# Gathers of a graph layer: the bound taken off 32 of 36 per tile, unused places of the other four given an index out of range

## The chip, the cores and the metric

The kernel runs on one core of a Trainium2 chip. The metric is the time on the device in microseconds (us) of one execution, as the median of three runs. Engines are named as in the profile: PE (TensorE matmuls), PEld (its weight loads), DVE (VectorE), ACT (ScalarE), POOL (GpSimd), SP (SyncE).

## The reference

One layer over 6250 nodes with 256 features and 206,250 directed edges that are sorted by destination. Each edge has one of 16 relations. What matters here is the first of its three parts, a sum over edges by destination and relation:

```
xn = _layernorm(x, axis=-1)
xw = jnp.einsum('nd,rdh->nrh', x, W_rel)
messages = xw[src, edge_type]
agg = jax.ops.segment_sum(messages, dst, num_segments=NUM_NODES)
out = agg + x @ W_self + bias
...
x = x + _L0_gnn_ref(xn, edge_index, edge_type_16, ...) + _L0_mix_ref(xn[None], ...)[0]
x = x + _L0_ffn_ref(_layernorm(x, axis=-1)[None], ...)[0]
```

The other two parts are a mixing layer (query, key, value with normalised squares) and a feed-forward layer with four experts of which two are taken.

## The kernel before

The nodes stand in 49 tiles of 128, and each tile has two half tiles of 64 nodes, 98 half tiles in all. A half tile's edges lie next to each other, since they are sorted by destination. It gets 2304 places (`CAP`), 18 blocks (`BLOCKS`) of 128, which begin at its first edge. It has fewer edges than places: with these inputs 2105 on the mean, 2235 at the most, so the last places of a half tile hold edges of the next one. They are gathered too, and a key that fits no node of the half tile makes them count for nothing.

**Start.** The normalised rows are written to a table in DRAM, 1 KB for each node (a high and a low f16 part). Beside that the edges are found: POOL fetches 2304 sources, destinations and types for each of the 98 half tiles, one half tile to a partition (`src_g`, `dst_g`, `typ_g`, line 465). DVE subtracts the half tile's first node (`rel`, line 809), ACT turns the sources to floats (`srcf_g`, line 600), PE transposes 18 blocks of sources and 18 blocks of keys (`turn`, line 1206), and ACT and DVE copy them to `idx_t` and `key_t` (lines 606 and 838). So in `idx_t` each block is one column of 128 indices. Between these steps DVE, ACT and POOL go on normalising seven chunks of nodes (`ln_dve`, `ln_act`, `ln_pool`).

**Loop.** For each tile POOL issues 36 indirect DMAs (`TB`, line 495). Each reads 128 rows of the table, one for each partition, by a column of `idx_now`, into one of 36 slots of `ring`. Six gathers share a semaphore (`RB`), so PE waits for six at a time. Each gather is given a bound, `own.shape[0] - 1`, which all indices keep. In the middle of a tile POOL copies the next tile's indices (line 479). DVE builds a one-hot matrix from the keys for each block (line 913), and PE multiplies the slot by it (line 1271) into PSUM, from where ACT and DVE take a high and a low part (lines 629 and 932). Then PE multiplies the sums by the relations' weights (lines 1285 to 1293). A slot is gathered anew once PE has used it in the tile before (`blocks_used`).

In the first 17 tiles the steps of the mixing layer stand between the blocks, in the other 32 those of the feed-forward layer, three steps of each for two or for one tile, by tables of places. The order of the work on each engine is written out; there is no scheduler. SP issues the loads and stores.

Of the kernel before, what the change touches and what calls it, by code (L numbers as in the profile page):

```python
# [14 lines left out]
P = 128  # L15
# [8 lines left out]
GN = 64  # L24
GT = P // GN
NG = T * GT
PAIRS = GN * R
DEG = E / N
BLOCKS = 18
CAP = BLOCKS * P  # L30
TB = GT * BLOCKS
# [21 lines left out]
AHEAD = 8  # L53
MSLOT = TB // MS
PSLOT = 2 * TB // PS

# [36 lines left out]
def build(nc, x, src, dst, etype, w_rel, w_self, g_bias, w_qkv, b_qkv, w_out, b_out, s_w1, s_b1,  # L95
# [3 lines left out]
    with ctx:  # L99
        def sb(name, shape, dt=F32):  # L100
            return ctx.enter_context(nc.sbuf_tensor(name, shape, dt))

        def sem(name):
            return ctx.enter_context(nc.semaphore(name))
# [50 lines left out]
        ring = sb("ring", [P, TB, 2 * D], F16)  # L155
# [24 lines left out]
        def chunk(flat, width):  # L180
# [8 lines left out]
        wr_f = wr[:, :, :, :, :].rearrange("p a b c d -> p (a b c d)").bitcast(F32)  # L189
        src_g, dst_g, typ_g = (wr_f[0:NG, j * CAP:(j + 1) * CAP].bitcast(I32) for j in range(3))  # L190
        key_g, srcf_g = (wr_f[0:NG, j * CAP:(j + 1) * CAP] for j in (3, 4))
        wstage = (work[:, 12:12 + RH, :], work[:, 12 + RH:12 + 2 * RH, :])
        st = sb("st", [P, CH, 6])
        mv = sb("mv", [P, CH, 2])
# [32 lines left out]
        names = """search_in consts_in x_in0 x_in1 weights_in mixing_in bias_in rel_in0 rel_in1 pad_made edges_pad  # L227
            rows_in next_in ln_done sd_ready xn_ready hi_ready lo_ready tab_out0 tab_out1 rf_ready rf_wide
            row_ready row_got start_ready edges_got edges_kf srcf_ready turned turned_k turned_s prep_dve
            prep_act rel_lo mixw_pe idx_ready keys_ready hot_ready blocks_used hi_done lo_done w_done xg_in  # L230
            u_half u_ready u_out bias_parts batches bad_ready flag_sum flag_ready gp_clear gp_in0 gp_in1 gp_in2
            gp_key gp_wide gp_made gp_got gp_sum gp_new gp_out gp_row_in gp_row_made gp_row_out gp_done dve_g
            m_qtc m_q_out m_qt m_q2 m_q4 m_nb m_q2n m_sum m_in m_turned m_xnt m_xnt_out m_k m_k2 m_k2n m_k4
# [3 lines left out]
        s = {n: sem(n) for n in names}  # L237
# [201 lines left out]
        def _(pool):  # L439
# [4 lines left out]
            pool.memset(bad[:, :], 0.0).then_inc(s["idx_ready"], 1)  # L444
            pool.memset(gate[:, :], 1.0).then_inc(s["idx_ready"], 1)
            pool.memset(eps_ln[:, :], EPS_LN).then_inc(s["idx_ready"], 1)

            def ln_pool(n, buf):

                c = 2 * n + buf  # L450
                pool.wait_ge(s["hi_ready"], c + 1)
                pool.tensor_tensor(tabc[buf][:, :, D:2 * D], xnc[buf], tabc[buf][:, :, 0:D], ALU.subtract)\
                    .then_inc(s["lo_ready"], 1)
# [5 lines left out]
                                    bounds_check=ROWS - 1, oob_is_err=False).then_inc(s["row_got"], 16)  # L459
# [4 lines left out]
            for full, own in ((dst_p, dst_g), (src_p, src_g), (typ_p, typ_g)):  # L464
# [3 lines left out]
                                        bounds_check=E, oob_is_err=False).then_inc(s["edges_got"], 16)  # L468
# [8 lines left out]
            def indices(t, parity):  # L477

                pool.tensor_copy(idx_now[:, parity, :],
                                 idx_t[:, bass.ds(GT * t, GT), :].rearrange("p g b -> p (g b)"))\  # L480
                    .then_inc(s["idx_ready"], 1)

            def gather(t, parity, own):

                pool.wait_ge(s["idx_ready"], t + 7)
                for b in range(TB):
                    if b == BLOCKS:
                        if not isinstance(t, int) or t:
                            for r in range(TB // RB):
                                pool.wait_ge(got[r], t * (RB * 16))  # L490
                        indices(t + 1, 1 - parity)
                    if b % RB == 0 and (not isinstance(t, int) or t):
                        pool.wait_ge(s["blocks_used"], (t - 1) * TB + b + RB)
                        pool.sem_inc(s["batches"], 1)
                    pool.indirect_dma_start(ring[:, b, :], None, own,  # L495
                                            bass.IndirectOffsetOnAxis(ap=idx_now[:, parity, b:b + 1], axis=0),
                                            bounds_check=own.shape[0] - 1, oob_is_err=False)\
                        .then_inc(got[b // RB], 16)

            def gather_all(own):  # L500
                indices(0, 0)
                gather(0, 0, own)
                with pool.Fori(0, T // 2) as k:
                    gather(2 * k + 1, 1, own)
                    gather(2 * k + 2, 0, own)
# [3 lines left out]
            with pool.If(general > 0):  # L509
# [5 lines left out]
                with pool.Fori(0, NEB) as k:  # L515
                    for j, full in enumerate((src_p, dst_p, typ_p)):
# [6 lines left out]
                                            bounds_check=NP - 1, oob_is_err=False).then_inc(s["gp_got"], 16)  # L523
                    pool.indirect_dma_start(gp_was, None, sums_d[:, :],
                                            bass.IndirectOffsetOnAxis(ap=gp_i[:, 3:4], axis=0),
                                            bounds_check=NG * PAIRS - 1, oob_is_err=False).then_inc(s["gp_got"], 16)
# [4 lines left out]
                                            None, bounds_check=NG * PAIRS - 1, oob_is_err=False)\  # L531
# [30 lines left out]
        def _(act):  # L562
# [161 lines left out]
            def g_and_p(t, half, p0, at=ACT_AT):  # L724
                for b in range(TB):
                    slot = half * TB + b
                    for k, a in enumerate(at[slot // PSLOT]):
                        if slot % PSLOT == a:
                            p_act(p0 + slot // PSLOT, STEPS[k])
                    if b % BLOCKS == LAST0:  # L730
# [14 lines left out]
        def _(dve):  # L745
            chain = {"n": 0}

            def link(ins):

                chain["n"] += 1  # L750
                ins.then_inc(s["dve_c"], 1)
                dve.wait_ge(s["dve_c"], chain["n"])


            def ln_dve(n, buf):
                c = 2 * n + buf
                last = isinstance(n, int) and c == NC_P - 1
                dve.wait_ge(x_in[buf], (n + 1 + last) * 16)
                K = 2 * CH + 1
                base = c * K  # L760
                for j in range(CH):
                    dve.bn_stats(st[:, j, :], xc[buf][:, j, :]).then_inc(s["dve_p"], 1)
                dve.wait_ge(s["dve_p"], base + CH)
                dve.memset(carrier[:, :], 0.0)
                for j in range(CH):
                    dve.bn_aggr(mv[:, j, :], st[:, j, :]).then_inc(s["dve_p"], 1)
                dve.wait_ge(s["dve_p"], base + 2 * CH)
                dve.nop().then_inc(s["ln_done"], 1)
                dve.wait_ge(s["sd_ready"], c + 2)
                dve.reciprocal(rstd[:, :], rstd[:, :]).then_inc(s["dve_p"], 1)  # L770
                dve.wait_ge(s["dve_p"], base + 2 * CH + 1)
                if not isinstance(n, int) or n:
                    dve.wait_ge(s["lo_ready"], c - 1)
                for j in range(CH):
                    ins = dve.tensor_scalar(xnc[buf][:, j, :], xc[buf][:, j, :], mv[:, j, 0:1], rstd[:, j:j + 1],
                                            ALU.subtract, ALU.mult)
                ins.then_inc(s["xn_ready"], 1)
# [30 lines left out]
            rel = dst_g.bitcast(F32)  # L808
# [8 lines left out]
            link(dve.tensor_reduce(bad[0:NG, 1:2], gate[0:NG, 0:2 * BLOCKS], AX.X, ALU.add))  # L817

            link(dve.tensor_scalar(bad[0:NG, 2:3], rel[:, CAP - 1:CAP], float(GN), None, ALU.is_lt))
            ln_dve(2, 0)  # L820

            dve.wait_ge(s["xn_ready"], NC_P - 2)
# [114 lines left out]
            def u_part(t):  # L937
                dve.wait_ge(s["w_done"], t + 1)
                if not isinstance(t, int) or t:
                    dve.wait_ge(s["u_out"], t * 16)  # L940
                dve.scalar_tensor_tensor(u_g[:, :], GB[:, D:2 * D], 0.0, x_g[:, :], ALU.max, ALU.add)\  # L941
                    .then_inc(s["u_half"], 1)
                dve.wait_ge(s["u_half"], t + 1)
                dve.tensor_tensor(u_g[:, :], u_g[:, :], GB[:, 0:D], ALU.add).then_inc(s["u_ready"], 1)
# [223 lines left out]
            def g_and_p(t, half, p0, at=DVE_AT, u_late=True):  # L1168
                for b in range(TB):
                    slot = half * TB + b  # L1170
                    next_hot(t, b)
                    if b == U_AT and u_late:
                        u_part(t - 1)
                    for k, a in enumerate(at[slot // PSLOT]):
                        if slot % PSLOT == a:
                            p_dve(p0 + slot // PSLOT, STEPS[k])
                    if b % BLOCKS == LAST0 + 1:
# [17 lines left out]
        def _(pe):  # L1195
# [7 lines left out]
            def turn(k, source, bank):  # L1203
                for j in range(min(4, BLOCKS - 4 * k)):
                    b = 4 * k + j
                    last = nc.tensor.transpose(bank[:, j * P:j * P + NG], source[:, b * P:(b + 1) * P],
                                               ident[0:NG, 0:NG])
                last.then_inc(s["turned"], 1)

            pe.wait_ge(s["srcf_ready"], 1)  # L1210
            for k in range(5):
                turn(k, srcf_g, banks[k])
            pe.wait_ge(s["edges_kf"], 1)
            for k in range(5):
# [287 lines left out]
```

## Time and profile before

| what | value |
|---|---|
| median of three runs | 2501.25 us (2501.07 to 2501.67) |
| the profiled execution | 2497.64 us |
| its span in the trace | 2496.1 us |
| PE busy, POOL busy, DVE busy | 80%, 74%, 51% of the span |
| granted TensorE clock, mean | 0.922 of full speed |

The busy shares are means over a start of about 105 us without gathers, 49 tiles, and an end of some 50 us in which the last tile is finished. On POOL a gather counts as busy for the time that the profile gives the instruction, not until its rows have landed. Idle time stands in the profile with what ended it; "issue" means that no wait on another engine ended it.

### The profile page before, as it was taken

How to read it: one execution, taken by the hardware profiler on the slowest of the kernel's cores; microseconds unless marked ns; L12 is line 12 of the kernel's file. 1: busy time of each engine (PE TensorE's matmuls, PEld its weight loads, DVE VectorE, ACT ScalarE, POOL GpSimd, SP SyncE). 2: the span in 40 equal slices, each digit the busy share in tenths (PEclk: the TensorE clock that was granted, in tenths of full speed). 3: DMA queues.
4: the chain of work that ended last, by engine and by line, in shares of the span. 5: the costliest groups of instructions: out<-in, count | busy, mean ns of one | idle time of the engine just before them, and what ended most of it. 6: DMA issues, size and time to landing. Idle time of an engine off the chain costs nothing.

```text
span 2496.1 us, 52957 instructions
## 1 busy us (share of the span) xinstructions
PE 1997.9 (80%) x17028; PEld 1614.8 (65%) x17028; DVE 1264.7 (51%) x4513; ACT 682.3 (27%) x1708; POOL 1842.0 (74%) x1836
## 2 busy tenths in 40 slices
PE   0267788778778778988889888898998898888896
PEld 0255566556556557767767776776776777776775
DVE  5665545544654554454454454454454454454453
ACT  1322212222221222322232232232232232232232
POOL 2477777777777777777777777777777777777771
PEclk9879889999999999999998999998999998999997
DMA  8644444444444444444443444443444443443441
GB/s 252 203 135 134 129 124 134 135 126 126 138 126 125 137 129 120 130 119 116 129 120 114 130 119 115 122 126 116 120 128 115 120 128 116 118 130 114 119 126 26
DMA packets 171598, 317.81 MB, mean 127 GB/s; under 512 B 38444, under 2 KB 113967, under 8 KB 171147
## 3 DMA queue, kind: packets, MB, share of 16 engines
q0 software_dynamic: 85184, 234.68, 33.5%
q1 hardware_dynamic: 84664, 81.19, 10.3%
q10 hardware_dynamic: 1638, 0.84, 0.1%
q14 instruction: 89, 0.73, 0.1%
q8 instruction: 23, 0.38, 0.1%
HBM read 284.60 MB, written 34.46 MB: 128 GB/s over the span
## 4 chain that ended last, share of the span: by engine, by line
PE 39%; POOL 35%; issue 12%; DMA 8%; DVE 4%; POOLq 1%; ACT 1%; DVEq 0%; SPq 0%; ACTq 0%
POOL ring L495 34%; PE bank L1290 11%; PE bank L1271 9%; DMA ring<-table,idx_now 5%; PE bank L1293 5%; PE bank L1285 3%; PE bank L1407 1%; PE bank L1432 1%; PE bank L1421 1%; PE bank L1416 1%; POOLq L495 1%; PE bank L1424 1%; PE bank L1402 1%; PE bank L1386 1%; DMA work<-L_gnn_W_rel 1%
## 5 line engine op out<-in xcount | busy, mean ns | idle before, releaser
L495 POOL DMA_INDIRECT ring<-table,idx_now x1764 | 1798.8, 1020 | 531.2 <-issue 491.4
L1271 PE MATMUL bank<-hot,ring 128*128 128x192 f16 (+9 forms) x8232 | 776.0, 249 | 338.6 <-DMA ring<-table,idx_now 299.3
L1271 PEld LDWEIGHTS bank<-hot,ring 128*128 128x128 f16 x8232 | 640.7, 102 | 451.2 <-issue 233.3
L913 DVE TENSOR_SCALAR hot<-iota,key_now,hot_v 128x128 f16<-128x128 f16 (+5 forms) x1772 | 518.6, 350 | 52.8 <-PE bank L1271 31.1
L1290 PE MATMUL bank<-wr,s_hi 128*128 128x256 f16 x3136 | 368.4, 277 | 0.0
L1290 PEld LDWEIGHTS bank<-wr,s_hi 128*128 128x128 f16 x3136 | 313.1, 100 | 55.9 <-issue 9.3
L932 DVE SCALAR_TENSOR_TENSOR s_lo<-s_hi,bank 128x512 f16<-128x512 f16 x392 | 250.2, 678 | 63.6 <-ACT s_hi L629 63.5
L629 ACT ACTIVATE s_hi<-bank 128x512 f16<-128x512 f32 x392 | 211.7, 592 | 198.2 <-PE bank L1271 190.3
L1293 PE MATMUL bank<-wr,s_lo 128*128 128x256 f16 x1568 | 187.2, 273 | 0.0
L1293 PEld LDWEIGHTS bank<-wr,s_lo 128*128 128x128 f16 x1568 | 153.4, 98 | 17.7
L941 DVE SCALAR_TENSOR_TENSOR u_g<-bank,x_g 128x256 f32<-128x256 f32 x49 | 20.7, 422 | 265.2 <-PE bank L1293 265.2
L964 DVE SCALAR_TENSOR_TENSOR work<-work,bank 128x256 f16<-128x256 f16 x49 | 20.4, 417 | 263.0 <-ACT work L639 263.0
L717 ACT ACTIVATE work<-bank,b_col 128x128 f32<-128x128 f32 x49 | 18.0, 367 | 422.0 <-PE bank L1424 422.0
L1159 DVE TENSOR_TENSOR work<-work,bank 128x256 f32<-128x256 f32 x49 | 20.7, 422 | 188.0 <-ACT work L719 188.0
L639 ACT ACTIVATE work<-bank 128x256 f16<-128x256 f32 x49 | 18.8, 383 | 330.0 <-PE bank L1304 328.5
L1407 PE MATMUL bank<-work,ew 128*128 128x128 f32 x784 | 101.0, 285 | 0.0
L1407 PEld LDWEIGHTS bank<-work,ew 128*128 128x128 f32 x784 | 97.3, 202 | 0.0
L1285 PE MATMUL bank<-wown,xnt_g 128*128 128x512 f16 x294 | 92.4, 462 | 0.0
L696 ACT ACTIVATE work<-bank 128x256 f32<-128x256 f32 x49 | 18.8, 383 | 228.4 <-PE bank L1392 228.4
L692 ACT ACTIVATE stat<-stat,eps_ln 128x1 f32<-128x1 f32 x49 | 14.4, 294 | 222.6 <-DVE stat L1118 203.0
L1313 PE MATMUL bank<-wkq,work 128*128 128x512 f16 x294 | 73.5, 387 | 0.0
L709 ACT ACT_TABLE_LOAD x49 | 62.9, 1283 | 0.9
(203 smaller groups left out, 2022.7 us busy)
## 6 DMA issues: line engine op xcount, KB each, us to landing
ring<-table,idx_now POOLq DMA_INDIRECT x1764
work<-table SPq DMA_DIRECT2D x49, 128.0 KB
xnt_d<-work SPq DMA_DIRECT2D x49, 128.0 KB
xnt_g<-xnt_d SPq DMA_DIRECT2D x49, 128.0 KB
q2nt_d<-work SPq DMA_DIRECT2D x49, 128.0 KB
work<-q2nt_d SPq DMA_DIRECT2D x49, 128.0 KB
x_g<-x SPq DMA_DIRECT2D x48, 128.0 KB
u_d<-u_g SPq DMA_DIRECT2D x48, 128.0 KB
```

The lines of the kernel that those rows point to most:

```text
L495: pool.indirect_dma_start(ring[:, b, :], None, own, bass.IndirectOffsetOnAxis(ap=idx_now[:, parity, b:b + 1], axis=0), bounds_check=own.sh ...
L629: act.activation(s_hi[:, h, :, n0:n0 + BANK_N], banks[2 * q + h][:, :].rearrange("p (n r) -> p r n", r=R), ACT.Copy, scale=1.0 / SCALE).th ...
L709: act.activation(gate[:, 4:8], gate[:, 0:4], ACT.Exp, bias=stat[:, 8:9], accum_out=stat[:, 9:10]).then_inc(s["p_exp"], 1)
L913: dve.tensor_scalar(hot[:, b % OH, 0:w], iota16[:, lo * R:hi * R], key_now[:, b:b + 1], hot_v[:, b % BLOCKS:b % BLOCKS + 1], ALU.is_equal, ...
L932: dve.scalar_tensor_tensor(s_lo[:, h, :, n0:n0 + BANK_N], s_hi[:, h, :, n0:n0 + BANK_N], -SCALE, banks[2 * q + h][:, :].rearrange("p (n r) ...
L1271: last = mm(banks[2 * q + h][:, (l - q * BANK_N) * R:(r - q * BANK_N) * R], ring[:, b, part * D + h * P:part * D + (h + 1) * P], hot[:, b ...
L1285: mm(GB[:, :], xnt_g[:, part, h, :], wown16[:, w, h, :], start=False, stop=False)
L1290: mm(GB[:, D:2 * D], s_hi[:, h, r, :], wr[:, w, h, r, :], start=False, stop=False)
L1293: last = mm(GB[:, D:2 * D], s_lo[:, h, r, :], wr[:, 2, h, r, :], start=False, stop=(h == H - 1 and r == R - 1))
L1313: last = mm(B5[:, :], xnt_m[:, part * D + h * P:part * D + (h + 1) * P], wkq16[:, w, h, :], start=False, stop=(h == H - 1 and w == 2))
L1386: last = mm(B5[:, 0:D], q2nt_p[:, h * P:(h + 1) * P], m1[:, h, :], start=(h == 0), stop=(h == H - 1))
L1407: last = mm(B5[:, j * P:(j + 1) * P], ew1[:, h, j, :], xn2t[:, h * P:(h + 1) * P], start=(h == 0), stop=(h == H - 1))
```

## The change

Of the 18 gathers of a half tile 16 lose their bound. The last two, blocks 16 and 17 (`SKIP_FROM` is 16), keep it. In the start DVE makes a mask of the last 256 places whose destination is not below the half tile's end, as 0 or 2^20 (`NOWHERE`), and adds it to the source indices, so these places get an index far out of range, and the gather passes them over. PE's transposes of blocks 16 to 19 wait for that (`far_ready`). With these inputs 18,697 of the 225,792 places become such ones: 65 of 128 in block 16 and 126 of 128 in block 17 on the mean, and in 88 of 98 half tiles all of block 17. POOL sets the last two slots of the ring to zero at the very start, because they may now keep what lay there before.

```diff
+SKIP_FROM = BLOCKS - 2
+NOWHERE = float(2 ** 20)
...
+        far_g = wr_f[0:NG, 5 * CAP:5 * CAP + CAP - SKIP_FROM * P]
...
+            pool.memset(ring[:, TB - 2:TB, :], 0.0)
...
                     pool.indirect_dma_start(ring[:, b, :], None, own,
                                             bass.IndirectOffsetOnAxis(ap=idx_now[:, parity, b:b + 1], axis=0),
-                                            bounds_check=own.shape[0] - 1, oob_is_err=False)\
+                                            bounds_check=own.shape[0] - 1 if b % BLOCKS >= SKIP_FROM else None,
+                                            oob_is_err=False)\
                         .then_inc(got[b // RB], 16)
...
             link(dve.tensor_scalar(bad[0:NG, 2:3], rel[:, CAP - 1:CAP], float(GN), None, ALU.is_lt))
+
+            link(dve.tensor_scalar(far_g, rel[:, SKIP_FROM * P:CAP], float(GN), NOWHERE, ALU.is_ge, ALU.mult))
+            dve.wait_ge(s["srcf_ready"], 1)
+            dve.tensor_tensor(srcf_g[:, SKIP_FROM * P:CAP], srcf_g[:, SKIP_FROM * P:CAP], far_g, ALU.add)\
+                .then_inc(s["far_ready"], 1)
             ln_dve(2, 0)
...
             for k in range(5):
+                if 4 * k + 4 > SKIP_FROM:
+                    pe.wait_ge(s["far_ready"], 1)
                 turn(k, srcf_g, banks[k])
```

On DVE, in the start, after the checks of the edges and ahead of the fifth chunk's statistics, the changed kernel has these rows (line numbers are those of the changed kernel; `wr` is the weight tile whose space the edge lists use, `bad` holds the checks):

```order
L820 TENSOR_TENSOR gate<-wr,group_c 98x18 [waits dve_c]
L822 TENSOR_REDUCE bad<-gate 98x1 [waits dve_c]
L824 TENSOR_SCALAR bad<-wr 98x1 [waits dve_c]
L826 TENSOR_SCALAR wr<-wr 98x256 [waits dve_c]
L828 TENSOR_TENSOR wr<-wr 98x256 [waits srcf_ready,dve_c]
L767 BN_STATS st<-ring 128x6 [waits x_in0]
L767 BN_STATS st<-ring 128x6 x6
```

Lines 826 and 828 are new and stand ahead of everything that DVE does later in the start. On PE, in the same place, the transposes of the sources are cut after the 16th block by a wait:

```order
L1210 MATMUL bank<-ident,rfb 98x125 [waits rf_ready,search_in]
L1216 MATMUL bank<-ident,wr 128x98 [waits srcf_ready]
L1216 MATMUL bank<-ident,wr 128x98 x15
L1216 MATMUL bank<-ident,wr 128x98 [waits far_ready]
L1216 MATMUL bank<-ident,wr 128x98
L1216 MATMUL bank<-ident,wr 128x98 [waits edges_kf]
L1216 MATMUL bank<-ident,wr 128x98 x11
```

Before, the 18 transposes of the sources followed each other after `srcf_ready`. The order of all gathers and of everything in the loop is as it was.

## Rows read from the trace of the kernel before

**Rows 1.** The page's parts 1 and 3: busy time by engine; POOL's DMA queue.

```profile
PE 1997.9 (80%) x17028; PEld 1614.8 (65%) x17028; DVE 1264.7 (51%) x4513; ACT 682.3 (27%) x1708; POOL 1842.0 (74%) x1836
...
q0 software_dynamic: 85184, 234.68, 33.5%
```

**Rows 2.** POOL's instructions by line: count | busy, mean ns | idle before, what ended it.

```profile
L495 POOL DMA_INDIRECT ring<-table,idx_now x1764 | 1798.8, 1020 | 531.2 <-issue 491.4 <-PE bank L1271 27.4 <-DMA ring<-table,idx_now 11.6
...
L465 POOL DMA_INDIRECT wr<-dst_p,ei x1 | 1.1, 1053 | 1.0 <-DVE ei L801 1.0
L465 POOL DMA_INDIRECT wr<-typ_p,ei x1 | 1.0, 1035 | 0.3 <-issue 0.3
L465 POOL DMA_INDIRECT wr<-src_p,ei x1 | 1.0, 1021 | 0.3 <-issue 0.3
```

**Rows 3.** Line 495 alone: durations min/median/max in ns, first and last start.

```profile
L495 POOLq MOVE  x1764: 29/29/41, 104.4 to 2428.4; - x196
L495 POOL DMA_INDIRECT ring<-table,idx_now x1764: 1002/1006/2057, 105.2 to 2444.5; - x196
```

**Rows 4.** PE's waits over the span: total us, times, longest.

```profile
PE bank L1271 <- DMA ring<-table,idx_now: 299.3, 102, 9.5
...
PE bank L1271 <- DVE hot L913: 39.2, 22, 3.5
PE bank L1310 <- DVE work L964: 31.0, 45, 1.3
```

**Rows 5.** PE's waits for gathers, first in 150 to 950 us, then in 950 to 2440 us.

```profile
PE bank L1271 <- DMA ring<-table,idx_now: 114.1, 42, 5.2
PE bank L1271 <- DMA ring<-table,idx_now: 153.4, 54, 5.2
```

**Rows 6.** Busy time in the same two stretches: PE, PEld, DVE, ACT, POOL, clock, DMA, GB/s.

```profile
150.00:950.00 800.00, 628.59 (x5248) 474.55 (x5246) 405.46 (x1400) 190.64 (x623) 620.55 (x613) 0.93 0.45 130
950.00:2440.00 1490.00, 1302.56 (x11381) 1088.73 (x11378) 747.14 (x2797) 439.50 (x1016) 1149.09 (x1166) 0.93 0.42 121
```

**Rows 7.** Line 495 alone, 977.75 to 978.05 us: start of a move, start of a gather.

```profile
L495 POOLq MOVE  x1: 29/29/29, 977.9 to 977.9; - x1
L495 POOL DMA_INDIRECT ring<-table,idx_now x1: 1007/1007/1007, 978.0 to 978.0; - x1
```

**Rows 8.** POOL's timeline at a batch's start and at an index copy: start, us, idle before.

```profile
976.70 1.01 POOL L495 DMA_INDIRECT ring<-table,idx_now  x1 [0.30 <-issue]
978.01 1.01 POOL L495 DMA_INDIRECT ring<-table,idx_now  x1 [0.30 <-PE bank L1271]
979.32 1.00 POOL L495 DMA_INDIRECT ring<-table,idx_now  x1 [0.30 <-issue]
...
1001.30 0.23 POOL L479 COPY idx_now<-idx_t 128x36 int32 x1
1001.70 1.03 POOL L495 DMA_INDIRECT ring<-table,idx_now  x1 [0.17 <-issue]
```

**Rows 9.** Timeline of the start, where the change adds work and behind it.

```profile
62.33 2.12 ACT L600 ACTIVATE wr<-wr 98x2304 f32<-98x2304 int32 x1 [0.85 <-issue]
66.64 0.15 DVE L819 TENSOR_SCALAR bad<-wr 98x1 f32<-98x1 f32 x1
66.83 2.38 DVE L762 BATCH_NORM_STATS2 st<-ring 128x6 f32<-128x256 f32 x7
81.94 3.40 ACT L606 ACTIVATE idx_t<-bank 128x392 int32<-128x392 f32 x5
93.43 0.38 SPq L274 DMA_DIRECT2D table<-ring  x1
105.20 1.14 POOL L495 DMA_INDIRECT ring<-table,idx_now  x1 [0.88 <-POOL idx_now L479]
```

**Rows 10.** Timeline: DVE work on 256 columns, a memset of 2 KB a partition, POOL's first wait.

```profile
1013.32 0.41 DVE L1122 TENSOR_SCALAR work<-work,stat 128x256 f32<-128x256 f32 x1
1002.30 0.42 DVE L944 TENSOR_TENSOR u_g<-u_g,bank 128x256 f32<-128x256 f32 x1
1.14 0.53 POOL L441 MEMSET zeros<- 128x512 f32 x1
23.42 1.18 POOL L456 DMA_INDIRECT wr<-dst,ei  x1 [21.45 <-issue]
```

More of the change, by code:

```diff
@@ L229, in build @@
             row_ready row_got start_ready edges_got edges_kf srcf_ready turned turned_k turned_s prep_dve
-            prep_act rel_lo mixw_pe idx_ready keys_ready hot_ready blocks_used hi_done lo_done w_done xg_in
+            prep_act rel_lo mixw_pe idx_ready keys_ready far_ready hot_ready blocks_used hi_done lo_done w_done xg_in
             u_half u_ready u_out bias_parts batches bad_ready flag_sum flag_ready gp_clear gp_in0 gp_in1 gp_in2
```

## The prediction

> **What bounds the kernel now.** I began with the busy shares, in which PE leads with 80% and POOL has 74% [rows 1], and they mislead. The view by line shows why: POOL's 1764 gathers are busy for 1798.8 us, and the idle time in front of them, 531.2 us, is ended by nothing but "issue" for 491.4 us of it [rows 2]. Busy and idle together are 2330 us, and the gathers run from 105.2 to 2444.5 us, which is 2339 us [rows 3]. So POOL does one gather after the other from the first to the last, at 2339 / 1763 = 1.327 us each or 47.8 us for a tile's 36, and waits for nobody. The short pauses of 0.30 us that stand between the gathers in the timeline [rows 8] belong to its own pace.
>
> The waits of PE say the same from the other side. It waited 299.3 us for gathered rows, more than for all else in the loop: the next two are 39.2 and 31.0 us [rows 4]. By stage: 114.1 us of 800 in the mixing stage and 153.4 us of 1490 in the feed-forward stage [rows 5]. A tile takes some 48 us, so that is 6.8 and 5.0 us for a tile. POOL sets the pace, and PE stands 5 to 7 us a tile behind it. A nanosecond on every gather is 1.76 us of the whole, 0.07%, up to the point where PE takes over.
>
> **The change part by part.** The sum is made against the profiled execution, 2497.64 us, of which 2496.1 is its span; the median of the runs shown is 3.6 us above that, and I add these at the end. Within 0.2%, 5 us, this kernel's times can't be told apart.
>
> *The register move.* With a bound, each gather is preceded by a 29 ns move on POOL's queue, 1764 of them [rows 3]; the changed program keeps 196. I cost it at nothing. In front of a batch of six the move starts at 977.9 us and the gather at 978.0, the gather before having ended at 976.70 + 1.01 = 977.71, so there it comes some 0.2 us into the pause [rows 7, 8]; the pause is 0.30 us, the same as at the next gathers. After the copy of indices the pause is 0.17 us, with a bound as everywhere. So the move hides in a pause that is made by something else. If it did not hide, it would be 1568 x 0.029 = 45 us.
>
> *The gather without a bound.* 32 a tile, 1568 in all; none is in the trace. Least gain: nothing, if the check costs nothing. I found no reason for a loss, since the instruction is asked to do less, but no row excludes one either; I leave that to the last rival. Most: what PE has to give, 299 us, since beyond that POOL is not the bound; 299 / 1568 is 0.19 us a gather. In between I reason from what one gather does for each of 128 indices: read it, compare it, scale it, add a base, write the source side and the destination side of a transfer. If all of the median 1006 ns went by indices and these six steps cost the same, the compare would be 168 ns (an estimate). But the three gathers of the start have 98 indices and not 128, also with a bound, and take 1053, 1035 and 1021 ns [rows 2]: 23% fewer indices, no less time. So much of the microsecond does not go by the number of indices. I take 50 ns, a third of that estimate, and keep both ends. 1568 x 0.050 = 78 us.
>
> *The four gathers that pass places over.* 196 in all; 18,697 / 196 = 95 of 128 places are passed over on the mean. If the time went by the places that are fetched, each would save 95/128 of 1006 ns, 750 ns or 147 us together. By the gathers of 98 indices the saving is nothing. I take a fifth of the upper end, 150 ns: 196 x 0.15 = 29 us. That a gather without rows lands sooner is worth little: POOL's pace does not hang on the landing. Nor does the saved traffic count: the gathers' queue uses 33.5% of the DMA engines [rows 1].
>
> The Trainium skill speaks against both gains: "DMA: Bandwidth & Descriptors", section "Anatomy of one DMA — SWDGE (gpsimd) path", has the generation of descriptors as small, and says that many can be emitted before the incremental cost shows. By that rule neither the compares nor the places passed over would count and the time would be the one before, 2502 us; the gathers of 98 indices, at 1.02 to 1.05 us, agree with it, and nothing in this trace contradicts it. It is the first rival below.
>
> *The start.* Two new DVE instructions on 98x256 floats stand ahead of the fifth chunk's statistics, which begin at 66.83 us, right after line 819 [rows 9]. The nearest rows are 0.41 and 0.42 us for 128x256 [rows 10]; with a semaphore's turn, 0.9 us. The lists they need are there: ACT ends line 600 at 64.45 us. Everything that DVE does behind them moves by this amount: the chunks, then the last store of the table, issued at 93.43, then the first gather at 105.20 [rows 9]. So it counts in full, +0.9 us. PE's wait for `far_ready` holds the last two source transposes and the 18 key transposes behind them to about 67.7 us; ACT takes their results only at 81.94 us, so that is hidden with 10 us to spare. POOL's memset covers 2 KB a partition like one of 0.53 us and lies in front of a wait of 21.45 us [rows 10]: nothing.
>
> *The sum.* 2497.6 - 78 - 29 + 1 = 2391, and with the 3.6 us 2395 us, 4.2% below before. It asks 2.2 us a tile of PE's 5 to 7 us of waits, so nearly all of it should arrive. What is late next stays POOL, at about 1.26 us a gather; PE's clock, 0.93 in both stages [rows 6], may rise a little as PE waits less.
>
> **The rivals.**
>
> *Nothing changes.* The bound is free, the count of places is free, as the rule of the skill above has it. For it: the three gathers of 98 indices, and the move hidden in the pause. Against it: it needs both durations to stay within 3 ns, since 5 us over 1764 gathers is no more. 2501.25 + 0.9 = 2502 us. 0.13.
>
> *PE becomes the bound.* The check is a large part of the 1.006 us, 0.19 us or more. Then PE's 299.3 us of waits go, the waits for DVE and ACT [rows 4] stay or grow: 2501 - 299 = 2202, and some ten us of new waits make it 2215 us. For it: a gather's 1002 to 1006 ns are so even [rows 3] that a fixed loop makes them, and what is in that loop I don't know. Against it: 98 indices are not faster than 128. 0.14.
>
> *Passing over costs more than it saves.* The place is POOL, blocks 16 and 17. An index out of range may take a longer way than one in range, 95 times in such a gather. Nothing in the trace shows one. The longest gather of the trace took 2057 ns [rows 3]; at that price the 196 cost 196 x 1.05 = 206 us more, so 2501 + 206 - 78 + 1 = 2630 us, and 2708 without a gain on the others. It decides from 78 / 196 = 0.40 us a gather on if the others gain 50 ns each, and from 5 / 196 = 0.03 us if they gain nothing. 0.22.
>
> *An index out of range is still a transfer.* If a place passed over gets a stand-in, the 29 us fall away and the rest stays: 2395 + 29 = 2424 us. This is inside the forecast's own range.
>
> **How the numbers follow.** The forecast, with the stand-in case in it, gets 0.51 and by itself reaches from 2316 (0.1 us on each gather without a bound, 0.15 us on the four) to 2486 us (10 ns and nothing). With the first rival 0.13, the second 0.14 and the third 0.22 that makes faster 0.65, same 0.13, slower 0.22. The range goes down to the second rival, 2215 us, and up past the first to 2530 us, where the passing over costs 0.15 us a gather and the check was free; what it leaves out is the dear part of the third rival, about 0.16, and a little below 2215.
>
> **What would show it.** The gathers of the 32 plain blocks and those of the last two blocks should be told apart by duration: 0.95 us and 0.85 us on the mean by my forecast, 1.006 us for both by the first rival, below 0.82 by the second, above 1.4 us for the last two blocks by the third. The pause of 0.30 us should stay, with 196 moves left; if it shrinks by 29 ns or more the move was not hidden. PE's wait for gathered rows should fall from 299 to some 200 us; if it is near nothing and the waits for line 913 grow, PE has become the bound. The packets of POOL's queue should fall from 85,184 if places passed over make no transfer. The first gather should start near 106.1 us. The forecast is wrong if the gathers' durations don't move or if the last two blocks get longer.

## The result, and the profile after

The changed kernel took 2422.78 us (median of four runs, 2419.92 to 2425.53) where the kernel before took 2501.16 us: a ratio of 0.9687, 95% interval 0.9671 to 0.9704. That is 78 us less, of 106 forecast. The profiled execution has a span of 2421.6 us, 74.5 us less than before.

POOL's gathers by line, as in [rows 2], then line 499 alone, as in [rows 3] (line 499 is line 495 of before):

```profile
L499 POOL DMA_INDIRECT ring<-table,idx_now x1764 | 1725.9, 978 | 530.9 <-issue 496.5 <-PE bank L1283 19.6 <-DMA ring<-table,idx_now 14.3
```

```profile
L499 POOL DMA_INDIRECT ring<-table,idx_now x1764: 952/957/1973, 105.7 to 2372.1; - x196
L499 POOLq MOVE  x196: 29/29/41, 112.6 to 2356.6; - x196
```

The mean gather went from 1020 to 978 ns. POOL's time in gathers fell from 1798.8 to 1725.9 us, and these 72.9 us are nearly all of the span's difference. The idle time in front of the gathers is what it was, 530.9 for 531.2 us, though 1568 of the 1764 moves are gone. POOL still works without a stop from 105.7 to 2372.1 us.

The timeline of POOL around a half tile's end shows the kinds of gather apart; the two at 1016.51 and 1017.83 are blocks 16 and 17, with the bound:

```profile
1013.99 0.96 POOL L499 DMA_INDIRECT ring<-table,idx_now  x1 [0.30 <-issue]
1015.25 0.96 POOL L499 DMA_INDIRECT ring<-table,idx_now  x1 [0.30 <-issue]
1016.51 1.02 POOL L499 DMA_INDIRECT ring<-table,idx_now  x1 [0.30 <-issue]
1017.83 1.01 POOL L499 DMA_INDIRECT ring<-table,idx_now  x1 [0.30 <-issue]
1018.85 0.22 POOL L483 COPY idx_now<-idx_t 128x36 int32 x1
1019.24 1.00 POOL L499 DMA_INDIRECT ring<-table,idx_now  x1 [0.17 <-issue]
1020.54 0.97 POOL L499 DMA_INDIRECT ring<-table,idx_now  x1 [0.30 <-issue]
1021.82 0.96 POOL L499 DMA_INDIRECT ring<-table,idx_now  x1 [0.30 <-issue]
```

A plain gather fell from 1.006 to 0.957 us. Blocks 16 and 17 did not fall: 1.02 and 1.01 us, a little above the 1.006 of before (by the medians of the trace's records 1018 ns each). And the two gathers behind them are longer than plain ones, 0.97 at 1020.54, and 1.00 at 1019.24, which comes after the copy of indices (a gather there took 1.03 before, [rows 8]). The experiments come back to this.

The page's line on small packets, before:

```profile
DMA packets 171598, 317.81 MB, mean 127 GB/s; under 512 B 38444, under 2 KB 113967, under 8 KB 171147
```

and after, with the line on POOL's queue:

```profile
DMA packets 171597, 298.73 MB, mean 123 GB/s; under 512 B 43084, under 2 KB 118632, under 8 KB 171147
...
q0 software_dynamic: 85184, 215.61, 32.0%
```

The queue moved 234.68 - 215.61 = 19.07 MB less, in the same 85,184 packets as in [rows 1]. Over 18,697 places passed over that is 1020 bytes each of the 1024 of a row: 4 bytes for each of them were still moved. The packets of the trace say the same place by place. 4640 more of them are under 512 bytes: these have 16 bytes each, where the queue's packets of four rows have 4096. Another 67 have 1036, 2056 or 3076 bytes, which is three, two or one of the four rows passed over (25, 20 and 22 packets), and 4 x 4640 + 3 x 25 + 2 x 20 + 22 is just 18,697. So a place passed over is not left out of the transfer, it is a very small one.

PE's waits, as in [rows 4] (line 1283 is line 1271 of before, 923 is 913):

```profile
PE bank L1283 <- DMA ring<-table,idx_now: 255.7, 98, 9.0
...
PE bank L1283 <- DVE hot L923: 10.5, 10, 2.5
```

PE waits 44 us less for rows and 29 us less for one-hots. It still stands behind POOL, 5 us a tile. In the start, where [rows 9] has line 819 and behind it the fifth chunk's statistics, there are now:

```profile
66.63 0.15 DVE L824 TENSOR_SCALAR bad<-wr 98x1 f32<-98x1 f32 x1
66.81 0.29 DVE L826 TENSOR_SCALAR wr<-wr 98x256 f32<-98x256 f32 x1
67.14 0.42 DVE L828 TENSOR_TENSOR wr<-wr 98x256 f32<-98x256 f32 x1
67.48 2.38 DVE L767 BATCH_NORM_STATS2 st<-ring 128x6 f32<-128x256 f32 x7
67.62 2.55 PE L1216 MATMUL bank<-ident,wr 98*128 98x98 f32 x14 [0.46 <-DVE wr L828]
105.73 1.42 POOL L499 DMA_INDIRECT ring<-table,idx_now  x1 [0.55 <-POOL idx_now L483]
```

The statistics begin 0.65 us later than before, and the first gather 0.53 us later.

### The profile page after: what moved, and what is told of

Its sections match the earlier page's. It is cut to its first block and busy times, and to the rows that moved or that the text cites. A ratio compares the mean times of both kernels' runs of the same rounds, so it can differ in the third digit from the quotient of the medians.

```text
span 2421.6 us, 51392 instructions
## 1 busy us (share of the span) xinstructions
PE 1982.2 (82%) x17028; PEld 1605.8 (66%) x17028; DVE 1263.6 (52%) x4515; ACT 682.9 (28%) x1708; POOL 1769.6 (73%) x1837
## 3 DMA queue, kind: packets, MB, share of 16 engines
q0 software_dynamic: 85184, 215.61, 32.0%
## 5 line engine op out<-in xcount | busy, mean ns | idle before, releaser
L499 POOL DMA_INDIRECT ring<-table,idx_now x1764 | 1725.9, 978 | 530.9 <-issue 496.5
L1283 PE MATMUL bank<-hot,ring 128*128 128x192 f16 (+9 forms) x8232 | 760.2, 247 | 270.8 <-DMA ring<-table,idx_now 255.7
L1283 PEld LDWEIGHTS bank<-hot,ring 128*128 128x128 f16 x8232 | 631.4, 101 | 375.2 <-issue 171.2
L923 DVE TENSOR_SCALAR hot<-iota,key_now,hot_v 128x128 f16<-128x128 f16 (+5 forms) x1772 | 512.6, 347 | 35.9 <-PE bank L1283 19.2
L714 ACT ACT_TABLE_LOAD x49 | 62.9, 1283 | 0.9
```

Source lines behind the costliest of these rows:

```text
L499: pool.indirect_dma_start(ring[:, b, :], None, own, bass.IndirectOffsetOnAxis(ap=idx_now[:, parity, b:b + 1], axis=0), bounds_check=own.sh ...
L714: act.activation(gate[:, 4:8], gate[:, 0:4], ACT.Exp, bias=stat[:, 8:9], accum_out=stat[:, 9:10]).then_inc(s["p_exp"], 1)
L923: dve.tensor_scalar(hot[:, b % OH, 0:w], iota16[:, lo * R:hi * R], key_now[:, b:b + 1], hot_v[:, b % BLOCKS:b % BLOCKS + 1], ALU.is_equal, ...
L1283: last = mm(banks[2 * q + h][:, (l - q * BANK_N) * R:(r - q * BANK_N) * R], ring[:, b, part * D + h * P:part * D + (h + 1) * P], hot[:, b ...
```

## The experiments

Theory 1: the gain is the check of the bound, some 50 ns a gather, and the passing over brings nothing. Rival A: the gain is the smaller traffic. Rival B: the gain is the move of the bound into a register. Beyond that the two odd facts above were open: why blocks 16 and 17 are dearer than before, and why two gathers behind them are.

| run | time, us | ratio to before, 95% interval |
|---|---|---|
| no bound at all, all places fetched | 2404.01 | 0.9613 (0.9600 to 0.9626) |
| bound on all, unused places out of range | 2498.24 | 0.9992 (0.9983 to 1.0002) |
| the changed kernel, all indices in range | 2418.28 | 0.9676 (0.9663 to 0.9690) |
| no bound, block 17 with 64 places | 2399.39 | 0.9598 (0.9585 to 0.9611) |
| the changed kernel again | 2419.74 | 0.9670 (0.9654 to 0.9685) |
| bound held in a register | 2500.58 | 0.9997 (0.9987 to 1.0006) |
| bound on the last six of 18 | 2437.66 | 0.9746 (0.9727 to 0.9764) |
| bound on all, block 17 with 64 places | 2494.23 | 0.9972 (0.9959 to 0.9985) |

The first four were measured together, beside the kernel before with a median of 2499.78 us, the last four together beside it with 2502.41 us.

**No bound at all.** The kernel before, with this edit alone:

```diff
-                                            bounds_check=own.shape[0] - 1, oob_is_err=False)\
+                                            bounds_check=None, oob_is_err=False)\
```

> The kernel before with the bound off on all 36 gathers of a tile, and nothing else changed: all 2304 places are fetched. Theory 1 (the check itself is what the gathers were rid of, 49 ns each): all gathers near 957 ns, 1764 x 0.049 = 86 us less than before, 2415 us, so a few us below the changed kernel. Rival A (the 19 MB less of gathered rows made the gain, the bound is free): as before, 2501 us, gathers at 1006 ns.

```profile
L495 POOL DMA_INDIRECT ring<-table,idx_now x1764: 949/953/1973, 104.9 to 2352.3; - x196
...
q0 software_dynamic: 85184, 234.68, 34.1%
```

953 ns for 1006, all bytes moved, and 96 us gained where theory 1 said 86. Rival A is out. The whole of the change's gain, and more, is in this one edit.

**Bound on all, unused places out of range.** The changed kernel, with the bound put back:

```diff
-                                            bounds_check=own.shape[0] - 1 if b % BLOCKS >= SKIP_FROM else None,
+                                            bounds_check=own.shape[0] - 1,
```

> The changed kernel with the bound put back on all 36 gathers; the unused places still get an index out of range. Theory 1: gathers of the first 16 blocks back at 1006 ns, no gain, 2501 to 2506 us. Rival A (less traffic is the gain): near the changed kernel, 2423 us.

```profile
L499 POOL DMA_INDIRECT ring<-table,idx_now x1764: 1002/1006/1973, 105.9 to 2447.7; - x196
...
q0 software_dynamic: 85184, 215.61, 30.4%
```

The 19 MB are saved here as well, and the time is that of before. The median and the shortest gather are too, although a ninth of the gathers pass over most of their places; by the medians of the records, blocks 16 and 17 take 1006 ns like the others. So passing over costs POOL nothing and brings it nothing.

**The changed kernel with all indices in range.**

```diff
-NOWHERE = float(2 ** 20)
+NOWHERE = 0.0
```

> The changed kernel with 0 added in place of 2^20: the last two blocks keep their bound, and no index is out of range. Theory 1a (the 12 ns that blocks 16 and 17 lie above 1006, and the 13 ns of the two gathers behind them, come from places out of range): 1006 and 957 ns here, 196 x 0.025 = 5 us less than the changed kernel, 2418 us. Theory 1b (they come from gathers of two kinds standing next to each other): 1018 and 970 ns as in the changed kernel, 2423 us, and the bytes of POOL's queue back at 234.7 MB.

POOL's timeline at the same place as above, blocks 16 and 17 at 1014.02 and 1015.34:

```profile
1012.77 0.95 POOL L499 DMA_INDIRECT ring<-table,idx_now  x1 [0.30 <-issue]
1014.02 1.01 POOL L499 DMA_INDIRECT ring<-table,idx_now  x1 [0.30 <-issue]
1015.34 1.01 POOL L499 DMA_INDIRECT ring<-table,idx_now  x1 [0.30 <-issue]
1016.35 0.23 POOL L483 COPY idx_now<-idx_t 128x36 int32 x1
1016.74 1.00 POOL L499 DMA_INDIRECT ring<-table,idx_now  x1 [0.17 <-issue]
1018.04 0.97 POOL L499 DMA_INDIRECT ring<-table,idx_now  x1 [0.30 <-issue]
1019.31 0.95 POOL L499 DMA_INDIRECT ring<-table,idx_now  x1 [0.30 <-issue]
```

The pattern stays without a single index out of range: 1.01, 1.01, 0.97 behind them, 0.95 else. The rounded rows can't tell 1.01 from the 1006 ns of before; the medians of the records by block can: 1015 ns for blocks 16 and 17, 967 for blocks 0 and 1 of a tile's first half, 953 for the other plain ones, where the changed kernel's first profile has 1018, 970 and 957. So theory 1b, not 1a: it comes from the two kinds of gather next to each other. But the time, 2418.28 us, is where 1a had put it, and all gathers are some 4 ns shorter than in the changed kernel's first profile. That has nothing to do with the indices, as the next run shows.

**The changed kernel again.**

> The changed kernel once more, beside the next three on one chip. In the run with 0 for 2^20 the plain gathers took 953 ns, in the changed kernel 957. If places out of range make every gather 4 ns dearer, 957 again and about 2422 us; if that was the chip or the day, 953 and about 2418 us.

```profile
L499 POOL DMA_INDIRECT ring<-table,idx_now x1764: 949/953/2011, 106.7 to 2368.2; - x196
```

953 ns here, and the ratio 0.9670 meets the 0.9676 of the run with all indices in range well inside both intervals. By block the medians are 1015, 967 and 953 ns as there. So the 4 ns are nothing of the kernel's; what made them stays open.

**Bound held in a register.** The kernel before, with its bound moved once ahead of the loop:

```diff
-                                            bounds_check=own.shape[0] - 1, oob_is_err=False)\
+                                            bounds_check=bound, oob_is_err=False)\
...
+                bound = pool.to_reg(own.shape[0] - 1)
                 indices(0, 0)
-                gather(0, 0, own)
+                gather(0, 0, own, bound)
...
```

> The kernel before with its bound put into a register once, so that the 1764 moves are gone and the bound is not. Theory 1 (the check costs, the move is hidden in the pause): 1006 ns, pauses of 305 ns, 2500 us. Rival B (the gain of the change is the move): 1764 x 0.029 = 51 us less or more, 2449 us or below, and shorter pauses.

```profile
L495 POOL DMA_INDIRECT ring<-table,idx_now x1764 | 1801.3, 1021 | 530.7 <-issue 496.5 <-PE bank L1272 20.5 <-DMA ring<-table,idx_now 13.4
```

```profile
L495 POOL DMA_INDIRECT ring<-table,idx_now x1764: 1002/1006/2022, 105.5 to 2447.3; - x196
```

No move is left on the gathers' line, the gathers are as long as before and so are the pauses, 530.7 us in all. Rival B is out.

**Bound on the last six of 18.** The kernel before, with this edit; every index is in range:

```diff
-                                            bounds_check=own.shape[0] - 1, oob_is_err=False)\
+                                            bounds_check=own.shape[0] - 1 if b % BLOCKS >= BLOCKS - 6 else None,
+                                            oob_is_err=False)\
```

> The kernel before with the bound kept on the last six gathers of each half tile and taken off the other twelve; every index is in range. Theory 1b' (two gathers behind each change of kind cost 9 to 14 ns more): blocks 12 and 13 near 1015, 14 to 17 at 1006, 0 and 1 near 967, the rest at 953 ns. Rival (every bounded gather in a program of both kinds costs 1015): all six at 1015 ns. Time by either: the run without a bound plus 12 x 49 x 0.053 = 31 us and 3 to 5 us, about 2439 us.

POOL's timeline from the last gather without a bound, over the six with one, to the next half tile:

```profile
1013.56 0.95 POOL L495 DMA_INDIRECT ring<-table,idx_now  x1 [0.31 <-issue]
1014.82 1.02 POOL L495 DMA_INDIRECT ring<-table,idx_now  x1 [0.30 <-issue]
1016.14 1.01 POOL L495 DMA_INDIRECT ring<-table,idx_now  x1 [0.30 <-issue]
1017.46 1.01 POOL L495 DMA_INDIRECT ring<-table,idx_now  x1 [0.30 <-issue]
1018.77 1.01 POOL L495 DMA_INDIRECT ring<-table,idx_now  x1 [0.30 <-issue]
1020.09 1.00 POOL L495 DMA_INDIRECT ring<-table,idx_now  x1 [0.30 <-issue]
1021.39 1.01 POOL L495 DMA_INDIRECT ring<-table,idx_now  x1 [0.30 <-issue]
1022.39 0.23 POOL L479 COPY idx_now<-idx_t 128x36 int32 x1
1022.79 1.00 POOL L495 DMA_INDIRECT ring<-table,idx_now  x1 [0.17 <-issue]
1024.09 0.97 POOL L495 DMA_INDIRECT ring<-table,idx_now  x1 [0.30 <-issue]
1025.36 0.95 POOL L495 DMA_INDIRECT ring<-table,idx_now  x1 [0.30 <-issue]
```

The rounded rows differ little, so here are the medians of the trace's records by block, over 98 half tiles: blocks 12 and 13 take 1015 ns, 14 to 17 take 1006 as in the kernel before, blocks 0 and 1 of the first half 967, all plain ones 953. It is the two gathers behind a change of kind, on either side, that cost more: 9 ns with a bound, 14 ns without. The time, 2437.66 us, is the forecast's 2439.

**64 places in block 17, without a bound and with one.** No half tile has an edge behind the 59th place there. Each is the kernel with (or without) a bound on all gathers, and this edit:

```diff
+            pool.memset(ring[:, TB - 1:TB, :], 0.0)
...
-                    pool.indirect_dma_start(ring[:, b, :], None, own,
-                                            bass.IndirectOffsetOnAxis(ap=idx_now[:, parity, b:b + 1], axis=0),
+                    n = P // 2 if b % BLOCKS == BLOCKS - 1 else P
+                    pool.indirect_dma_start(ring[0:n, b, :], None, own,
+                                            bass.IndirectOffsetOnAxis(ap=idx_now[0:n, parity, b:b + 1], axis=0),
```

> As the run without any bound, but block 17 of each half tile gathers only its first 64 places (no half tile of these inputs has an edge behind the 59th there): 64 indices in place of 128, 98 times. If the time of a gather went by its indices: block 17 near 480 ns, 98 x 0.48 = 47 us less than the run without any bound. If it doesn't, as the gathers of 98 indices in the start suggest: block 17 near 957 ns and the time the same within 2 us.

> As the run with 64 places in block 17, but with a bound on all gathers. Without a bound 64 places took 920 ns and 128 took 953. If the check costs 53 ns for 128 indices by the index (0.41 ns each), block 17 takes 920 + 26 = 946 ns and the time is 98 x 0.060 = 6 us below before, 2494 us; if it is a fixed 53 ns a gather, 973 ns and 3 us, 2497 us.

POOL's timeline, block 16 and block 17, first without a bound, then with one:

```profile
1005.34 0.95 POOL L497 DMA_INDIRECT ring<-table,idx_now  x1 [0.30 <-issue]
1006.60 0.92 POOL L497 DMA_INDIRECT ring<-table,idx_now  x1 [0.30 <-issue]
```

```profile
1021.66 1.01 POOL L497 DMA_INDIRECT ring<-table,idx_now  x1 [0.31 <-issue]
1022.97 0.96 POOL L497 DMA_INDIRECT ring<-table,idx_now  x1 [0.30 <-issue]
```

By the medians of the records, half the indices take 920 for 953 ns without a bound and 958 for 1006 with one. Neither expectation of the first run was met: not half the time, but not the same either. If the time goes in a straight line with the number of indices (two points are all there is), an index is worth 33 / 64 = 0.5 ns, and some 890 of the 953 ns don't go by the number at all. The check is worth 53 ns with 128 indices and 38 with 64, so in the same way about 15 / 64 = 0.23 ns an index and some 23 ns a gather: between the two cases that I had set against each other (946 and 973 ns). The durations say this; the two times that went with them, 2494 and 2497 us, lie too close together to be told apart. The two gathers behind block 17 take 953 and 1006 ns like all others, so a change in the number of indices alone does not make the next ones longer, as a change between bound and no bound does. The run without a bound and with 64 places in block 17 is the fastest, 2399.39 us, and does the whole computation for these inputs; against the run with all places fetched its intervals overlap (98 x 0.033 = 3 us by the records, 4.6 by the medians of the runs).

## Why the prediction was right, and where not

**The bound.** POOL sets the pace and the gathers go back to back: right, 72.9 us less in gathers gave 74.5 us off the span. PE had enough waiting to give, 256 us of it are left. The check at 50 ns a gather: 49 between the first two profiles, 53 between the later runs, 1568 x 0.049 = 77 us for the 78 of the sum. That the size came out so well was luck. I took a third of a compare's share in a cost that all goes by the index, in six equal steps. No run shows the steps, and with a bound 64 indices fewer save only 48 of 1006 ns; nearly half of the 53 ns, by the straight line above, is paid by the gather and not by the index. What POOL does in the 53 ns no trace shows. The row that I set against a cost by the index was not a fair one either: the three gathers of 98 indices fetch rows of 2304 values (packets of 9216 bytes in the trace) and not of 1 KB.

**The move.** Costed at nothing, and nothing it is: without it, with the bound kept, the ratio is 0.9997 and the pauses are as before. Reading the pause where the move comes late and where it comes early told this ahead of the run.

**The four gathers that pass places over.** This is the step that was mis-sized: 29 us of gain, measured none, and these are the 28 us by which 2422.78 lies above 2395. I had taken a fifth of a cost by the places fetched; but a place passed over stays a transfer of 4 bytes in as many packets, and POOL's time is the same with and without it. Blocks 16 and 17 were to take 0.85 us and took 1.018, longer than the 1.006 of before, so one of the prediction's own signs of being wrong, that the last two blocks get longer, came true for this term. Of these 12 ns some 3 are those by which every gather of that profile is longer than in the later one; the other 9 are the change of kind, which the sum did not have: 4 x 9 and 4 x 14 ns a tile, 49 x 92 ns = 4.5 us. Beside a kernel without any bound these gathers also keep the check, 196 x 53 ns = 10 us. Both together are about the 14 to 16 us by which the run without any bound is faster than the changed kernel in the later runs (0.9613 for 0.9670 and 0.9676 of before; the first measurement, 0.9687, with its gathers 4 ns longer, makes it 19). The rival in which an index out of range is still a transfer gave 2424 us, and its mechanism is what happened, 2422.78. That the number is met so closely is luck in part: it lacked the 4.5 us, and it added 3.6 us from the profiled execution to the median, while the changed kernel's median lies 0.5 us below its profiled execution.

**The rule weighed against it.** The Trainium skill's "DMA: Bandwidth & Descriptors", section "Anatomy of one DMA — SWDGE (gpsimd) path", has descriptor generation as small and little touched by the number of descriptors. For the number this case's traces agree: 64 indices fewer are 33 ns of 953. Of a check of a bound the section says nothing; that the rule covers it too was my reading, and the traces show otherwise: 53 ns a gather are small, but 1764 of them on the path are 93 us, 3.7% of the time.

**The start.** 0.9 us forecast, 0.65 us where the two instructions stand and 0.53 us at the first gather. One pair of profiles does not give the latter to that precision: with the old order of DVE's start the first gather begins between 104.9 and 105.7 us in the six profiles here, with the new one between 105.7 and 106.7 in four, and the means are 0.9 us apart. The memset took 0.95 and not 0.53 us, and the first wait covers it. The same 2 KB are 1024 values of 2 bytes here and 512 of 4 bytes in the row that I took:

```profile
1.90 0.95 POOL L450 MEMSET ring<- 128x1024 f16 x1
```

**PE's waits.** Forecast at some 200 us for gathers, measured 256. The gain was smaller, and 29 us of it went out of the waits for one-hots, which I had left as they were. PE's granted clock, which I thought might rise a little, is 0.929 of full speed over the span for 0.922.

**The other rivals.** PE did not become the bound, in no run: its waits for rows stay above 220 us even without any bound. That passing over costs more than it saves did not happen as that rival had it: with the bound on all gathers, places out of range leave the time at 0.9992 of before. What the last two blocks cost, about 15 us against no bound at all, comes from the bound that such places need and from the change of kind, far from the 78 us at which the rival would have decided.

## What to carry to other kernels

Where one engine's instructions go back to back for the whole run, look at what each of them is asked to do beside the work: an option that is never used here, a bound on indices that are always in range, was worth 3.9%. A saving that needs this option kept on some of them must be weighed against the option's own cost there, and against a change of kind in the sequence. Saved bytes were worth nothing here, 19 MB less at 0.9992 of the time, because POOL's time per gather set the pace; and the number of places in a gather counted little, 33 of 953 ns for half of them. By these numbers fewer gathers would help and smaller ones hardly; no run here had fewer.

## What the runs showed of the hardware that I had not expected

- A gather of 128 rows takes 953 to 957 ns on POOL without a bound and 1006 with one; 64 rows take 920 and 958. The pause of 305 ns to the next gather depends on neither, nor on the register move.
- An index beyond the bound still moves 4 bytes: 1020 of 1024 bytes less for each, the number of packets unchanged.
- After a change between gathers with and without a bound, the next two take 9 ns (with) or 14 ns (without) more. That it is two, on both sides, is shown, and that a change in the number of indices does not do it; why, stays open.
- The same kernel's plain gathers took 957 ns in one profile and 953 in the other, so 4 ns between runs that were not measured together mean nothing.
